# Pairing the steps of a sampling loop, with four sampling matrices instead of two

### What does this kernel compute?

```python
out = relu(group_norm(conv1x1(x, w1)))
om = conv3x3(out, w_off) + b_off            # 27 channels
off_x, off_y, mask = om[:, :9], om[:, 9:18], sigmoid(om[:, 18:])
py, px = grid_y + off_y, grid_x + off_x     # a position per tap and pixel
sampled = bilinear_sample(out, py, px) * mask[:, None]
out = einsum('bckhw,ock->bohw', sampled, w2)
out = relu(group_norm(out)); out = group_norm(conv1x1(out, w3)); out = relu(out + x)
...                                         # attention, then experts
```

### What does the change do?

On TensorE, `bcast_y` runs two steps ahead instead of one, and `bcast_x` three instead of two. The taps of a step come before its `bcast_y`. `sample` is issued in every odd step, for two steps. Four sampling matrices are kept instead of two; the two further ones lie in `t_tok`, which is written later. The other engines' lists are put in matching order; the group-norm work of the first half moves by one or two steps.

```diff
--- before.py
+++ after.py
@@ -294,6 +294,15 @@
         def landed_at(j):
 
             return 16 * (j // NSLOT + 1)
+
+        NS = 4
+
+        def s_at(i, t):
+
+            n = i % NS
+            if n < NS // 2:
+                return s_sb[:, n, t, :]
+            return t_tok[:, 4 * (n - NS // 2) + 2 * t:4 * (n - NS // 2) + 2 * t + 2, :].rearrange("p a c -> p (a c)")
 
         YC = K9 * CB // 2
         NY = 2 * TT
@@ -625,7 +634,7 @@
                 for t in range(2):
                     for h in range(2):
                         last = pe.matmul(pb[6 + j][64 * h:64 * h + 64, 0:HW], y_sb[:, TB * (2 * j + h) + t, k * CB:(k + 1) * CB],
-                                         s_sb[:, i % 2, t, h * HW:(h + 1) * HW], start=(k == 0 and t == 0),
+                                         s_at(i, t)[:, h * HW:(h + 1) * HW], start=(k == 0 and t == 0),
                                          stop=(k == K9 - 1 and t == 1))
                 last.then_inc(S["fin_mm"], 1)
 
@@ -678,29 +687,31 @@
             bcast_x(0)
             bcast_y(0)
             bcast_x(1)
+            bcast_y(1)
+            bcast_x(2)
             for i in range(2 * K9):
-                if i + 2 < 2 * K9:
-                    bcast_x(i + 2)
-
                 c, step = divmod(i, 3)
                 if c + 2 < NCHUNK and step == 0:
                     select(3 * (c + 2))
-                if i + 1 < 2 * K9:
-                    bcast_y(i + 1)
+                if i + 3 < 2 * K9:
+                    bcast_x(i + 3)
+                if i < NY // 2:
+                    taps_of_tile(NY // 2 + i)
+                if i == K9 + 2:
+                    gn2_average(0)
+                if i == 2 * K9 - 1:
+                    gn3_average(0)
+                if i + 2 < 2 * K9:
+                    bcast_y(i + 2)
+                if i % 2 == 1:
+                    sample(i - 1)
+                    sample(i)
+                if c + 2 < NCHUNK and step == 0:
+                    select(3 * (c + 2) + 1)
                 if c + 2 < NCHUNK and step == 1:
                     select(3 * (c + 2) + 2)
-                sample(i)
-                if c + 2 < NCHUNK and step == 0:
-                    select(3 * (c + 2) + 1)
-                if i < NY // 2:
-                    taps_of_tile(NY // 2 + i)
-
-                if i == K9:
-                    gn2_average(0)
-                if i == K9 + 3:
+                if i == K9 + 4:
                     conv3(0)
-                if i == K9 + 7:
-                    gn3_average(0)
 
 
             xt_evs = [0]
@@ -1085,9 +1096,10 @@
                 hat(c, 1)
             hat_x(0)
             hat_x(1)
+            hat_x(2)
             for i in range(2 * K9):
-                if i + 2 < 2 * K9:
-                    hat_x(i + 2)
+                if i + 3 < 2 * K9:
+                    hat_x(i + 3)
                 c, step = divmod(i, 3)
                 if c + 2 < NCHUNK:
                     if step == 0:
@@ -1361,12 +1373,14 @@
                 dve.tensor_copy(y_out(n), pb[y_bank(n)][:, 0:YC]).then_inc(S["y_ev_v"], 1)
 
             def hats_product(i):
+
+                hats_x = hx_sb[:, i % NHX, :]
                 dve.wait_ge(S["hy_mm"], i + 1)
                 dve.wait_ge(S["hx_cp"], i + 1)
-                if i >= 2:
-                    dve.wait_ge(S["fin_mm"], i - 1)
+                if i >= NS:
+                    dve.wait_ge(S["fin_mm"], i - NS + 1)
                 for t in range(2):
-                    ins = dve.tensor_tensor(s_sb[:, i % 2, t, :], pb[2 + 2 * (i % 2) + t][:], hx_sb[:, i % NHX, :], ALU.mult)
+                    ins = dve.tensor_tensor(s_at(i, t), pb[2 + 2 * (i % 2) + t][:], hats_x, ALU.mult)
                 ins.then_inc(S["s_set"], 1)
 
 
@@ -1437,21 +1451,21 @@
             hat_y(1)
             for i in range(2 * K9):
                 c, step = divmod(i, 3)
-                if step == 0 and c >= 1 and c + 1 < NCHUNK:
-                    hat_y(c + 1)
+                hats_product(i)
+                if step == 1 and c + 2 < NCHUNK:
+                    hat_x(c + 2)
                 if step == 2 and c + 2 < NCHUNK:
-                    hat_x(c + 2)
-                hats_product(i)
-
-                if i == K9:
+                    hat_y(c + 2)
+
+                if i == K9 + 1:
                     gn2_stats(0)
-                if i == K9 + 1:
+                if i == K9 + 2:
                     gn2_variance(0)
-                if i == K9 + 2:
+                if i == K9 + 3:
                     gn2_affine(0)
-                if i == K9 + 4:
+                if i == K9 + 6:
                     gn3_stats(0)
-                if i == K9 + 5:
+                if i == K9 + 7:
                     gn3_sums(0)
 
             def ln_variance(b, stage):
```

### What did one profiled run look like?

One profiled execution on the slowest core, in us unless ns is written; L12 is line 12 of the kernel. 1 busy time (PEld: TensorE's weight loads), 2 busy tenths in 40 slices (PEclk: granted clock), 3 DMA queues, 4 the chain that ended last, 5 costly groups with the idle time before them and its releaser, 6 DMA issues.

```text
span 287.5 us, 4941 instructions
## 1 busy us (share of the span) xinstructions
PE 251.4 (87%) x1434; PEld 201.5 (70%) x1435; DVE 202.1 (70%) x500; ACT 142.6 (50%) x252; POOL 96.1 (33%) x100
## 2 busy tenths in 40 slices
PE   7767699999999899977586999989999999999950
PEld 5556366655586798966474788877888888888840
DVE  0487967796884888895690499998676767576750
ACT  0276657772062876624419245753545455454520
POOL 3301633340111110047671032443452535343442
PEclk9997689999975999995579799999999999999995
DMA  7699970000093001122375803323223233333231
GB/s 216 161 364 384 387 257 3 0 0 0 18 320 103 2 0 36 39 75 94 135 194 165 255 20 58 56 39 53 53 46 56 55 59 56 55 56 55 37 35 20
DMA packets 24084, 28.89 MB, mean 100 GB/s; under 512 B 4096, under 2 KB 18944, under 8 KB 23936
## 3 DMA queue, kind: packets, MB, share of 16 engines
q1 hardware_dynamic: 16880, 20.25, 22.1%
q0 software_dynamic: 4368, 6.96, 13.3%
q10 hardware_dynamic: 2816, 1.43, 2.0%
HBM read 21.05 MB, written 7.59 MB: 100 GB/s over the span
## 4 chain that ended last, share of the span: by engine, by line
PE 39%; DMA 25%; DVE 17%; issue 7%; ACT 6%; ACTq 2%; POOLq 1%; POOL 1%; DVEq 0%
DMA out<-tiles,ids 23%; PE bank L627 6%; PE bank L731 3%; ACT high L1172 3%; PE bank L613 3%; PE bank L648 2%; DVE parts L1712 2%; PE bank L827 2%; PE bank L550 2%; PE bank L941 2%; PE bank L570 2%; PE bank L601 2%; ACT parts L1237 1%; PE bank L535 1%; DMA w_sb<-in_w1t 1%
## 5 line engine op out<-in xcount | busy, mean ns | idle before, releaser
L493 POOL DMA_INDIRECT out<-tiles,ids x23 | 43.7, 1901 | 78.7 <-DMA out<-tiles,ids 48.6
L1237 ACT ACTIVATE parts<-wo_all 128x1024 fp32r (+1 forms) x23 | 24.4, 1061 | 47.6 <-PE bank L966 47.6
L1712 DVE TENSOR_TENSOR parts<-wo_all,parts 128x1024 fp32r<-128x1024 f32 x23 | 28.2, 1225 | 11.6 <-ACT parts L1237 11.5
L933 PE MATMUL bank<-high,parts 128*128 (+1 forms) x92 | 31.8, 428 | 1.5 <-ACT parts L1243 1.5
L937 PE MATMUL bank<-high,parts 128*128 (+1 forms) x92 | 29.6, 404 | 0.0
L1369 DVE TENSOR_TENSOR wo_all<-bank,wo_all 128x512 f32<-128x512 f32 x36 | 23.1, 685 | 6.6 <-PE bank L613 6.5
L448 POOL TENSOR_TENSOR parts<-wv_all,parts 64x512 fp32r<-64x512 f32 x12 | 16.1, 1341 | 32.4 <-DVE parts L1350 22.1
L441 POOL TENSOR_TENSOR rstd<-var_e,neg_half 128x2 f32<-128x2 f32 (+2 forms) x13 | 9.9, 761 | 50.0 <-DVE var_e L1469 25.9
L458 POOL DMA_INDIRECT routed<-xrow,slot x16 | 17.9, 1120 | 13.3 <-DVE slot L1608 7.6
L1741 DVE TENSOR_SCALAR tiles<-bank,tiles 128x256 f32<-128x256 f32 x23 | 11.1, 482 | 14.9 <-PE bank L966 14.9
L731 PE MATMUL bank<-parts 128*128 128x256 f32 (+1 forms) x144 | 20.1, 290 | 1.3 <-ACT parts L1125 0.7
(11 more groups left out here) (195 smaller groups left out, 572.9 us busy)
## 6 DMA issues: line engine op xcount, KB each, us to landing
wg_all<-in_w_gate SPq DMA_DIRECT2D x8, 512.0 KB, 9.9
wv_all<-in_w_value SPq DMA_DIRECT2D x8, 512.0 KB, 11.5
wo_all<-in_w_out SPq DMA_DIRECT2D x8, 512.0 KB, 7.5
tiles<-routed SPq DMA_DIRECT2D x24, 132.5 KB
sel_om_sb<-in_sel POOLq DMA_DIRECT2D x1, 1152.0 KB, 7.0
x_sb<-in_x SPq DMA_DIRECT2D x4, 256.0 KB, 4.9
out<-t_tok SPq DMA_DIRECT2D x4, 256.0 KB
routed<-pad_rows SPq DMA_DIRECT2D x5, 132.5 KB
```

The lines of the kernel that those rows point to most:

```text
L493: pool.indirect_dma_start(out, bass.IndirectOffsetOnAxis(ap=ids[:, slot_:slot_ + 1], axis=0), y_moe[:, slot_, :], None, compute_op=ALU.add ...
L933: pe.matmul(o, xgT[:, slot_, 0, k * P:(k + 1) * P], w_high(k), start=(k == 0), stop=False)
L1237: act.activation(wo_r[:, 0, :], wo_all[:, bass.ds(e * (FT * C), FT * C)], ACT.Copy).then_inc(S["wo_hi"], 1)
L1712: dve.tensor_tensor(wo_r[:, 1, :], wo_all[:, bass.ds(e * (FT * C), FT * C)], wo_r[:, 0, :].bitcast(F32), ALU.subtract).then_inc(S["wo_lo"], 1)
```

### How long did it take before?

| | |
|---|---|
| time, median of 3 | 289.32 us (288.96 to 291.0) |
| profiled execution, its time and its span | 289.32 us, 287.5 us |
| busy over the span | TensorE 87%, VectorE 70%, ScalarE 50%, GpSimd 33% |
| 25 to 40 us, by 5 us: TensorE busy, granted clock | 4.55, 3.11, 5.00 us; 0.68, 0.66, 0.66 |
| 40 to 55 us: TensorE busy, ScalarE busy, granted clock | 15.00 us, 11.65 us, 1.00 |
| 55 to 80 us: TensorE busy, VectorE busy, granted clock | 24.47 us, 20.57 us, 1.00 |
| 80 to 85 us: TensorE busy, granted clock | 5.00 us, 0.78 |
| share of the chain that ended last: L627, L613 | 6%, 3% |

### What happened to the run time?

The edit cost 4.4% of the run time.

The changed kernel takes 301.81 us (median of 12 runs, 295.73 to 303.4), the kernel before 289.26 us (median of 12, 283.23 to 291.98). The ratio is 1.0441 with a 95% interval of 1.0310 to 1.0572; disturbed executions are left out of it, so it is not the quotient of the medians. The change costs some 12 us.

The account below looks back on a forecast made before the run. The prediction took TensorE to bound the loop, with ScalarE nearly as full. Waits of +6.5 us for taps less 2.5 us of gains gave +4.0 us, 293.3 us, range 287.5 to 299.

Parts of the forecast that it names:

- TensorE bounds the loop, and leans on ScalarE to evacuate in time: Sample loop: TensorE limits from first to last sample, 100% busy from 40 to 55 us; ScalarE busy 11.7 of 15 us.
- Five waits for the taps' single bank, 0.8 to 1.6 us each, 6.5 us together: TensorE before taps 9, 10, 12, 13 and 15: ScalarE evacuates the previous tile only behind distance, hat and mask; about +6.5 us.
- The sum, which holds 6.5 us of waits for taps and no other cost: Whole kernel: +6.5 us of taps waits less 2.5 us of gains makes +4.0 us, 293.3 us.
- Gains of 2.5 us, from fewer switches between samples and other products and a last product hidden behind samples: TensorE in the loop: nine fewer returns from samples give 1.8 us, partly lost again; with the last product hidden, about -2.5 us.
- The last product: End of the loop: the last product, 1.30 us on the chain of waits, would be hidden behind samples.
- Gaps may cost granted clock: TensorE in the loop: gaps might lower its granted clock, as at 30 to 35 us (0.66); a slower-side risk, no size given.

### Why the prediction missed

The kernel got slower, as forecast, but by 12.5 us to 301.81 us instead of by 4 us to 293.3 us, beyond the range's upper end of 299.

**The main cause** is TensorE's order within a step. The change moved the third select of a chunk from ahead of a sample group to behind the samples, where the second stood already, and the taps from the end of a step to ahead of its y broadcast, so that what ScalarE has to do for a step is released late and asked back at once. Then TensorE works while ScalarE stands (8.7 us ahead of distances, 0.2 us before the change) and the other way round (11.5 us of waits of TensorE in the loop, 0.4 us before). With that order alone put back, samples one by one, and all the rest of the change kept, the kernel took 289.07 us, 1.0038 times the kernel before (0.9994 to 1.0082), and the loop (from VectorE's first sample product to the end of the last sample group) 45.5 us instead of 56.3; before the change it took 44.0. The clearest stretch is the one from the end of sample 1 to the end of sample 7, where all these runs had a granted clock of 1.00: 14.5 us before, 20.5 with the change, 14.7 with the order put back. Of the 12.3 us that the loop grew by, 6.0 lie there, 2.8 ahead of it and 3.5 behind it. With the samples unpaired and the new order kept it was 20.0 us there, and the loop stayed at 56.2 us.

What TensorE finds behind the samples waits until they are through: the select behind the first pair starts as the last matmul of the pair runs out, and none of its matmuls came earlier. So says the Trainium skill, "TensorE: Matmul & The Clock Gate", in "Step-by-step: what each phase is for": matmuls stay in program order, and only weight loads are pulled ahead. This trace agrees: the pair ends at 44.88 us and the select's first matmul stands at 44.81; the weight load of the x broadcast behind it stands at 45.03 us, while the select's matmuls run, and its matmul at 45.15.

Point by point:

- *TensorE bounds the loop, and leans on ScalarE to evacuate in time*: right, and the reason for all that followed.
- *Five waits for the taps' single bank, 0.8 to 1.6 us each, 6.5 us together*: the mechanism and the five places were right. Measured: 0.56, 1.50, 0.75, 1.50 and 0.75 us, 5.1 us in all. The first and the last, foreseen as the longest, are among the shortest.
- *The sum, which holds 6.5 us of waits for taps and no other cost*: this step failed. The late selects hold up the hats too, not only the taps. Behind the samples of steps 6 and 7, distance (0.70), hat (0.64), product with the mask (0.70), conversion (0.44) and GpSimd's subtraction (1.27 us) follow each other while TensorE has little left: it waited 1.13 us for that subtraction ahead of a y broadcast, and before it 1.04 us ahead of an x broadcast, for a copy that stood behind distance and hat in ScalarE's list. VectorE stood 14.5 us ahead of products with the mask, 1.1 us before. In all, 11.5 - 5.1 = 6.4 us of waits were left out. Of them 2.3 us were for GpSimd ahead of the last x broadcasts: the group-norm average moved two steps later and the x broadcasts one step earlier, and the hats between them on GpSimd came too late.
- *Gains of 2.5 us, from fewer switches between samples and other products and a last product hidden behind samples*: this term fell too. A pair of sample groups takes 1.88 us where two took 2 x 1.01 us, but from sample 1 to sample 7 the pairs won nothing (20.5 us, unpaired 20.0). The last product did not get hidden either: 1.29 us of products are on the chain after, at 86.94 us, since the last pair now stands behind the average for the third group norm, whose sums follow that product in VectorE's list.
- *Gaps may cost granted clock*: for the gaps in the middle of the loop this did not show. From 45 to 70 us TensorE was busy for only 2.74 to 3.94 of each 5 us, and the clock stayed at 1.00. It was low where the loop starts, as in the kernel before: up to the end of sample 1 the loop took 9.9 us at 0.52, near the lower of the two levels (1.2 GHz), and 7.1 us at 0.64 before. In two runs with the selects moved ahead of the samples and the taps emptied first, without and with GpSimd's work for the last hats moved ahead, this part took 10.0 us at 0.57 and 7.4 us at 1.00, so about 2.6 us hung on the clock there; the kernel before lost some 1.3 us in the same way (7.1 us, against 5.8 us at 1.00 in the run with the order put back). The difference, an estimate, is about 1.3 us of the 12.3. Behind the wait of 2.0 us for GpSimd the clock fell to 0.70 with the order put back (65 to 70 us), and stayed at 1.00 behind a wait as long in the changed kernel. Which gap costs clock stays open.

Moving the selects ahead of the samples took 5.0 us off the loop, emptying the taps first on ScalarE 3.4 us, both together 5.1 us: two ways into the same alternation. Of the 7.2 us that are then left over the loop before, 3.7 us are waits of TensorE at selects, which share one bank and now stand close together; that the bank is their cause was read from the waits and not tried.

Two things stay open. Pairs of samples in the old order of selects and taps were not tried. And behind sample 7 the loop got little back from the old order: 22.5 us before, 25.9 with the change, 25.0 with the order put back (at a mean granted clock of 0.93); with the second and third selects alone moved ahead of the samples it took 23.9 us, at 1.00. A wait of some 2 us for GpSimd stood in all three changed forms; with GpSimd's work for the last hats moved ahead of its group norm, 1.8 us of waiting for VectorE came in its place.

### What carries over to other kernels?

When instructions of one engine are grouped, look at what stood between them: a select, a group of samples and taps spread over a step gave ScalarE a step's time to answer, and the same instructions side by side made each a round trip. Count for every instruction that releases another engine how much work follows it before its answer is needed, along the whole list of the other engine and not only for the buffer next to it. A saving of switches on an engine that has come to wait in every step was worth nothing here.

### What did the runs show of the hardware?

A VectorE instruction on one element per partition took eight times its usual length beside a GpSimd one. With the last hats ahead on GpSimd, the timeline has:

```profile
68.59 0.15 DVE L1310 COPY grp<-bank 128x2 f32<-128x2 f32 x1
68.75 1.27 POOL L457 TENSOR_TENSOR parts<-wv_all,parts 64x512 fp32r<-64x512 f32 x1 [3.63 <-DVE parts L1368]
68.78 1.27 DVE L1311 TENSOR_TENSOR sm<-grp 128x1 f32<-128x1 f32 x1
...
70.08 0.16 DVE L1312 SCALAR_TENSOR_TENSOR var_e<-grp,sm 128x1 f32<-128x1 f32 x1
```

The middle VectorE row, two reads of one element in each partition, ends with GpSimd's subtraction (70.05 and 70.02 us); the five instructions of this line in the run have a median of 165 ns. The Trainium skill, "SBUF — State Buffer", section "SBUF: two separate sides", says that VectorE instructions with two inputs in SBUF and GpSimd instructions that read it take turns on a shared pair of ports, each holding it for its whole length. The trace agrees with its 1.27 us; and sample products, which read one input from PSUM, kept 0.68 us throughout.
